# Maxima of cross and self attention: three PSUM banks in turn

**Profile.** How to read it: one execution, slowest core, us unless ns; L and a number is a source line. 1 busy time by engine, 2 the same in 40 slices (tenths; PEclk the granted TensorE clock), 3 DMA queues, 4 the chain that set the end, 5 groups by cost and what they waited for, 6 DMA issues and landing times.

```text
span 1736.8 us, 29516 instructions
## 1 busy us (share of the span) xinstructions
PE 1383.9 (80%) x10550; PEld 614.4 (35%) x10550; DVE 1126.0 (65%) x4007; ACT 921.6 (53%) x1711; POOL 532.9 (31%) x678
## 2 busy tenths in 40 slices
PE   3545666666747899999999999998989999998746
PEld 3434444543322333333333333333333333332222
DVE  2467787775668777857667677767676777662221
ACT  0114454544521356465666666666666666676623
POOL 3153333241282605140423242424242424202010
PEclk9665656567857899999999999999999999999966
DMA  6251203010020102020112121211111212101010
GB/s 215 39 80 28 38 15 42 10 19 6 1 41 10 47 6 57 11 45 10 45 20 40 24 40 24 41 24 40 24 41 24 40 25 37 27 9 24 12 26 6
DMA packets 62194, 56.90 MB, mean 33 GB/s; under 512 B 26099, under 2 KB 56947, under 8 KB 61576
## 3 DMA queue, kind: packets, MB, share of 16 engines
q1 hardware_dynamic: 46544, 35.10, 11.1%
q0 software_dynamic: 14400, 15.66, 4.9%
q10 hardware_dynamic: 1104, 4.26, 0.7%
HBM read 9.06 MB, written 1.05 MB: 6 GB/s over the span
## 4 chain that ended last, share of the span: by engine, by line
PE 45%; DVE 12%; issue 8%; ACT 6%; POOL 4%; DMA 3%; SPq 0%; POOLq 0%; DVEq 0%; ACTq 0%
PE PS L1033 41%; PE PS L1093 4%; DVE minus_max L1737 3%; DMA room<-room 3%; ACT probs L803 2%; DVE cross_minus_max L1912 2%; ACT hidden L810 1%; POOL room L755 1%; DVE ctx_keys_stacked L1734 1%; DVE out_normed L1717 1%; DVE stats L1705 1%; ACT x_normed L791 1%; ACT h_channels L791 1%; POOL x_normed L599 1%; POOL room L603 1%
## 5 line engine op out<-in xcount | busy, mean ns | idle before, releaser
L803 ACT ACTIVATE probs<-PS 128x512 f32<-128x512 f32 x768 | 450.4, 595 | 328.9 <-PE PS L1033 323.0
L1737 DVE TENSOR_REDUCE minus_max<-PS 128x1 f32<-128x512 f32 x512 | 347.2, 687 | 195.3 <-PE PS L1033 192.9
L1033 PE MATMUL PS<-probs,values 128*32 128x256 f32 (+1 forms) x4096 | 275.5, 366 | 1.1 <-ACT probs L867 1.1
L571 POOL TENSOR_TENSOR rstd<-ve,minus_half 128x4 f32<-128x4 f32 x48 | 49.2, 1026 | 734.3 <-DVE ve L1712 734.0
L1734 DVE CUSTOM_DVE_ANT_0 ctx_keys_stacked<-PS,self_bias 128x512 bf16<-128x512 f32 x256 | 172.2, 688 | 98.0 <-PE PS L1033 95.7
L1033 PE MATMUL PS<-room 128*128 128x512 bf16 (+1 forms) x392 | 144.5, 384 | 6.7 <-DVE minus_max L1737 4.0
L810 ACT ACTIVATE hidden<-PS 77x512 f32<-77x512 f32 x192 | 111.9, 592 | 57.7 <-PE PS L1033 57.6
L1033 PEld LDWEIGHTS PS<-probs,values 128*32 128x32 f32 (+1 forms) x4096 | 86.0, 119 | 149.2 <-issue 93.8
L1033 PE MATMUL PS<-ctx_keys_stacked,room 128*128 128x154 bf16 (+1 forms) x640 | 73.9, 238 | 65.4 <-DVE cross_minus_max L1912 32.3
L1912 DVE TENSOR_REDUCE cross_minus_max<-PS 128x4 f32<-128x308 f32 x192 | 90.8, 473 | 43.4 <-PE PS L1033 40.1
L1033 PE MATMUL PS<-k_stacked,q_stacked 48*64 48x64 bf16 (+1 forms) x704 | 88.3, 278 | 34.6 <-issue 11.1
(11 more groups left out here) (220 smaller groups left out, 2444.8 us busy)
## 6 DMA issues: line engine op xcount, KB each, us to landing
room<-qk_parts SPq DMA_DIRECT2D x144, 32.0 KB
k_stacked<-qk_parts POOLq DMA_DIRECT2D x144, 32.0 KB, 3.2
room<-qk_parts POOLq DMA_DIRECT2D x144, 32.0 KB, 3.3
room<-room SPq DMA_DIRECT2D x72, 64.0 KB
room<-room POOLq DMA_DIRECT2D x72, 64.0 KB, 4.6
weights<-in_wpack ACTq DMA_DIRECT2D x1, 3200.0 KB
q_stacked<-qk_parts SPq DMA_DIRECT2D x48, 64.0 KB
k_stacked<-qk_parts SPq DMA_DIRECT2D x48, 64.0 KB
```

The source lines that it names most:

```text
L571: g.tensor_tensor(rstd_[:, :], ve_[:, :], mhalf[:, :], ALU.pow).then_inc(done, 1)
L803: a_.activation(GP[:, 4 * (grp % 2) + p % 4, :], PS[:, EXP_BANK["b_exp", u], :], ACT.Exp).then_inc(S["b_exp"], 1)
L1033: return t_.matmul(o, a, m, start=start, stop=stop, **kw)
L1737: v.tensor_reduce(mneg[:, t, 2 * j + i:2 * j + i + 1], PS[:, bank_a(n, a), :], AX.X, ALU.max, negate=True).then_inc(S["a_used"], 1)
```

**Starting point.**

| what | value |
|---|---|
| time, median of 3 (lowest to highest) | 1738.3 us (1735.97 to 1744.76) |
| profiled execution: time, span | 1738.6 us, 1736.8 us |
| granted TensorE clock, mean over the span | 0.871 |
| TensorE busy (matmul) | 1383.9 us (80%) |
| VectorE busy | 1126.0 us (65%) |
| ScalarE busy | 921.6 us (53%) |
| GpSimd busy | 532.9 us (31%) |
| first and last cross maximum | 695.8 us, 1683.2 us |

**Reference program.**

```python
def _attn(q, k, v, mask):
    s = jnp.einsum('bqhd,bkhd->bhqk', q, k) * scale
    s = jnp.where(mask, s, jnp.finfo(s.dtype).min)
    a = jax.nn.softmax(s, axis=-1)          # over 512 keys, or 77 in cross attention
    return jnp.einsum('bhqk,bkhd->bqhd', a, v)
...
x = x + g_msa * self_out                    # _attn(q, k, v, mask) @ attn_out_W
xc = _ln(x, normc_w) * (1 + sc_x) + sh_x
cross = _attn(qc, kc, vc, cond_kv_mask).reshape(b, s, d) @ co_W
x = x + g_x * cross
xm = _ln(x, norm2_w) * (1 + sc_mlp) + sh_mlp
x = x + g_mlp * (jax.nn.gelu(xm @ mlp_W1 + mlp_b1) @ mlp_W2 + mlp_b2)
```

**Patch.** In the points 35 to 55 of a slot with a cross item, self and cross maxima together take the banks 3, 2, 5 in turn (`MAX_BANK`), and each unit waits for the last user of its bank (`MAX_FREED`). The transposition at point 47 goes to bank 6 (`turn_bank`), and the waits that kept bank 5 for it are dropped; the transposition at point 53, which also uses bank 6, gets a wait for it.

```diff
--- before.py
+++ after.py
@@ -317,9 +317,21 @@
             n, a = (s + 1, p - A_FROM) if p >= A_FROM else (s, 64 - A_FROM + p)
             return (n, a) if item(n)[0] else (None, None)
 
-        def bank_a(n, a):
-
-            return (BANK_B if n == 0 and a < POINTS - A_FROM else BANK_A)[a % 2]
+        MAX_BANK, MAX_FREED, held = {}, {}, {}
+        for s in range(-1, N + 1):
+            turn = 0
+            for p in range(POINTS):
+                units = [("a_used", 64 * n + a) for n, a in (maxima_at(s, p),) if n is not None]
+                if item(s - 1)[0] and p in XA_AT:
+                    units.append(("xa_used", 16 * (s - 1) + XA_AT.index(p)))
+                for kind, u in units:
+                    if item(s - 1)[0] and XA_AT[0] <= p <= XA_AT[-1]:
+                        bank = (BANK_A[1], BANK_A[0], BANK_1)[turn % 3]
+                        turn += 1
+                    else:
+                        bank = (BANK_B if u < POINTS - A_FROM else BANK_A)[u % 2]
+                    MAX_BANK[kind, u], MAX_FREED[kind, u] = bank, held.get(bank)
+                    held[bank] = (kind, u + 1)
 
         EXP_BANK, EXP_FREED, held_b = {}, {}, {}
         for s in range(N + 2):
@@ -346,6 +358,10 @@
         def rotary(n):
 
             return (U[:, 0, :], U[:, 1, :]) if n < 2 else (HB[:, 0, :], HB[:, 1, :])
+
+        def turn_bank(n, half):
+
+            return BANK_1 if n == 0 or half else BANK_2[0]
 
         def unit_a(a):
             return a // 16 % 2, a // 4 % 4, 4 * (a // 32) + a % 4
@@ -941,7 +957,7 @@
                     if item(n)[0] and p == M_TURN[half] + 1:
                         if 2 * n + half:
                             act.wait_ge(half_rows(1 - half), 32 * (n + half))
-                        rows_out(mT, BANK_1, S["a_mTps"], 2 * n + half, S["a_mT"], 24)
+                        rows_out(mT, turn_bank(n, half), S["a_mTps"], 2 * n + half, S["a_mT"], 24)
                 if l1 and p == XM_TURN + 1:
                     rows_out(mTx, BANK_1, S["xa_mTps"], n1, S["xa_mT"])
                 if item(s)[0] and p == 3:
@@ -1132,9 +1148,8 @@
                 if a == 32:
                     pe.wait_ge(S["q_high"], 224 * (n + 1))
                     pe.wait_ge(S["k_high"], 192 * (n + 1))
-                if u >= 2:
-                    pe.wait_ge(S["a_used"], u - 1)
-                mm(PS[:, bank_a(n, a), :], QZs[n % 2][i][:, j, P * t:P * t + P], KSs[n % 2][:, j, :]).then_inc(
+                bank_freed(MAX_FREED["a_used", u])
+                mm(PS[:, MAX_BANK["a_used", u], :], QZs[n % 2][i][:, j, P * t:P * t + P], KSs[n % 2][:, j, :]).then_inc(
                     S["a_ready"], 1)
 
             def values_of(n, grp, part):
@@ -1185,13 +1200,10 @@
                     pe.wait_ge(S["xk_in"], 64 * (n + 1))
                     pe.wait_ge(S["x_in0"], 96 * (n + 1))
                     pe.wait_ge(S["x_in"], 96 * (n + 1))
-                if u:
-                    pe.wait_ge(S["xa_used"], 16 * n + u)
-                if XA_AT[u] > M_TURN[0] and XA_AT[u - 1] < M_TURN[0] and item(n + 2)[0]:
-                    pe.wait_ge(S["a_mT"], 2 * (n + 2) + 1)
+                bank_freed(MAX_FREED["xa_used", 16 * n + u])
                 for jj in range(2):
                     j = 2 * quarter + jj
-                    ins = mm(PS[:, BANK_1, 2 * NC * jj:2 * NC * jj + 2 * NC], QX[:, j, P * t:P * t + P],
+                    ins = mm(PS[:, MAX_BANK["xa_used", 16 * n + u], 2 * NC * jj:2 * NC * jj + 2 * NC], QX[:, j, P * t:P * t + P],
                              KCZ[:, j, :, :].rearrange("p i n -> p (i n)"))
                 ins.then_inc(S["xa_ready"], 1)
 
@@ -1427,11 +1439,9 @@
                 if n is not None:
                     maxima_of(n, a)
                 if item(s + 1)[0] and p == M_TURN[0]:
-                    if l1:
-                        pe.wait_ge(S["xa_used"], 16 * n1 + sum(x < p for x in XA_AT))
                     if s + 1:
                         pe.wait_ge(S["a_mT"], 2 * (s + 1))
-                    parts_turned(m3h[:, 0], BANK_1, S["a_m"], 2 * (s + 1), S["a_mTps"], 24)
+                    parts_turned(m3h[:, 0], turn_bank(s + 1, 0), S["a_m"], 2 * (s + 1), S["a_mTps"], 24)
                 if item(s)[0] and p == M_TURN[1]:
                     if l1:
                         pe.wait_ge(S["c1_x"], n1 + 1 + B)
@@ -1517,6 +1527,8 @@
                 if l3:
                     if p == 53:
                         pe.wait_ge(S["c2_xn"], 4 * order2("front", n3) + 4)
+                        if n3 >= 2:
+                            pe.wait_ge(S["a_mT"], 2 * (s + 1) + 1)
                         turned(front_banks(n3)[0], lambda t: front_norm(n3)[0][:, t, :], S["c2_xnT"])
                     if p == 55:
                         pe.wait_ge(S["c2_h"], order2("front", n3) + 1)
@@ -1731,10 +1743,10 @@
 
                     if 64 * n + a >= 2:
                         dve.wait_ge(S["a_used"], 64 * n + a - 1)
-                    v.tensor_tensor_reduce(biased[:, a % 2, :], PS[:, bank_a(n, a), :], MB[:, t, :], 1.0, TAKEN, ALU.add, ALU.max,
+                    v.tensor_tensor_reduce(biased[:, a % 2, :], PS[:, MAX_BANK["a_used", 64 * n + a], :], MB[:, t, :], 1.0, TAKEN, ALU.add, ALU.max,
                                            mneg[:, t, 2 * j + i:2 * j + i + 1]).then_inc(S["a_used"], 1)
                     return
-                v.tensor_reduce(mneg[:, t, 2 * j + i:2 * j + i + 1], PS[:, bank_a(n, a), :], AX.X, ALU.max,
+                v.tensor_reduce(mneg[:, t, 2 * j + i:2 * j + i + 1], PS[:, MAX_BANK["a_used", 64 * n + a], :], AX.X, ALU.max,
                                 negate=True).then_inc(S["a_used"], 1)
 
             def over_sums(chain, bank, half, k, ON_, rec_):
@@ -1910,7 +1922,8 @@
                         t, quarter = u // 4, u % 4
                         dve.wait_ge(S["xa_ready"], 16 * n1 + u + 1)
                         v.tensor_reduce(mnegx[:, t, 4 * quarter:4 * quarter + 4],
-                                        PS[:, BANK_1, 0:4 * NC].rearrange("p (j n) -> p j n", n=NC), AX.X,
+                                        PS[:, MAX_BANK["xa_used", 16 * n1 + u], 0:4 * NC].rearrange(
+                                            "p (j n) -> p j n", n=NC), AX.X,
                                         ALU.max, negate=True).then_inc(S["xa_used"], 1)
                     if p == XA_AT[15] + 1:
                         dve.wait_ge(S["xa_used"], 16 * n1 + 16)
```

**Predicted.** TensorE was taken to set the pace where the change acts. 45 stops at about 0.4 us make 18 us, two thirds of it, 12 us, reaching the end: 1726 us predicted, range 1714 to 1738 us.

**Effect.** New time over old: 0.9885, so faster.

Over five runs each, the median fell from 1738.64 us (1735.97 to 1746.32) to 1724.54 us (1718.29 to 1729.72). The ratio of the times is 0.9885, with a 95% interval from 0.9862 to 0.9909. The two medians alone would give 0.9919, which lies above that interval. The five runs of the kernel before were rather short ones: its median in the later sets was 1743.37 us (19 runs) and 1744.16 us (7 runs). The profiled execution of the changed kernel took 1724.54 us, with a span of 1722.5 us.

The account below looks back on a forecast made before the run.

Parts of the forecast that it names:

- The main cause: Cross maxima matmuls on TensorE: each waits for the reduction three places back, not the previous cross unit's, losing about 0.4 us per stop.
- That TensorE sets the pace: Where the change acts, TensorE was taken as the largest part of the chain that ended last, though it also stops for VectorE.
- The size of one stop: TensorE's wait before a cross matmul: about 0.4 us of the 0.93 us idling shown goes, about 0.5 us stays.
- The discount: Only two thirds of 18 us, 12 us, reaches the end; some stops reappear before a later unit or behind ScalarE.
- the number of waits: Cross matmuls waiting for the preceding cross unit's reduction: 45 stops, 32.3 us together; at about 0.4 us each, 18 us gained.
- The moved transposition counted as nothing: Point 47 leaving bank 5 drops one small wait per slot; the next cross unit waits for a later self reduction; net nothing.
- The way to the other side: Late VectorE stops TensorE ahead of self scores feeding ScalarE; 45 stops growing 0.2 us each would give 1747 us.

**Why the prediction was right.**

**The main cause is shown.** A cross unit's matmul now waits for the reduction three units back, the self maximum, in place of the cross unit before it. In a middle slot the three stops of TensorE went from 0.86, 0.94 and 1.05 us to 0.47, 0.55 and 0.67 us. With the old wait alone restored, and the three banks kept, the stops were 0.94, 1.02 and 1.10 us and the median was 1750.44 us, 0.39% above the kernel before.

**That TensorE sets the pace** was right for the slot as a whole, though not in every part of it (see below). A shorter stop showed in the length of the slot: 532.10 / 6 = 88.7 us before and 523.30 / 6 = 87.2 us after, both at full clock. The Trainium skill, page "Perfetto Trace Analysis", section "Optimization Strategy", reads the same gap repeating on the engine that should be saturated as a possible sign that there isn't enough SBUF or PSUM for the next tile. This case agrees, with 0.86, 0.94 and 1.05 us in slot after slot, but the third bank by itself bought nothing; the wait had to be loosened with it.

**The size of one stop** was right: about 0.4 us of each would go and the rest stay, as VectorE is behind by more than one short reduction. Measured were 0.38 to 0.39 us. For nine of the 45 it was too small. They lie in the last slot, where no self maxima stand between the cross units. There eight matmuls waited 0.57 us and one 0.93 us for the reduction just before them, 5.5 us in all, and with two more banks the nine stops became a single one of 0.89 us. TensorE's timeline at the end of that run of units, before and after:

```profile
1679.72 0.44 PE L1033 MATMUL PS<-ctx_keys_stacked,room 128*128 128x154 bf16 x2 [0.57 <-DVE cross_minus_max L1912]
...
1680.74 0.44 PE L1033 MATMUL PS<-ctx_keys_stacked,room 128*128 128x154 bf16 x2 [0.57 <-DVE cross_minus_max L1912]
...
1681.75 0.44 PE L1033 MATMUL PS<-ctx_keys_stacked,room 128*128 128x154 bf16 x2 [0.57 <-DVE cross_minus_max L1912]
```

```profile
1663.35 0.57 PE L1049 MATMUL PS<-ctx_keys_stacked,room 128*128 128x154 bf16 x6
1664.28 2.40 DVE L1924 TENSOR_REDUCE cross_minus_max<-PS 128x4 f32<-128x308 f32 x6
...
1664.82 1.21 PE L1049 MATMUL PS<-ctx_keys_stacked,room 128*128 128x154 bf16 x6 [0.89 <-DVE cross_minus_max L1924]
```

Three cross units run off together, and six reductions stand back to back, 2.40 us. From the first to the last cross matmul the last slot took 20.4 us before and 15.0 us with the change.

**The discount** was right in kind, and in the middle slots in size. The prediction gave 18 us for all stops and let two thirds of it, 12 us, reach the end, since some stops would turn up again before a later unit. The third stop of a middle slot did. From stop to stop the kernel before took 5.08 and 4.08 us (matmuls at 1173.71, 1178.79 and 1182.87), the changed one 4.69 and 4.08 us (1165.42, 1170.11 and 1174.19). So the second stop's 0.39 us was won, and the third's 0.38 us was not. Between the second and the third stop VectorE worked without a break, 5.07 of 5.10 us before and 4.77 of 4.80 us with the change, so there VectorE set the pace (columns of the two rows, before and after: stretch, its length, busy time of PE, PEld, DVE, ACT and POOL with numbers of instructions, granted clock, DMA share, GB/s):

```profile
1177.70:1182.80 5.10, 3.18 (x27) 1.04 (x26) 5.07 (x18) 2.34 (x4) 1.01 (x1) 1.00 0.01 2
```

```profile
1169.40:1174.20 4.80, 3.51 (x28) 1.08 (x28) 4.77 (x17) 2.38 (x4) 1.01 (x1) 1.00 0.01 3
```

**The mis-sized term is the number of waits.** The prediction's sum was 45 stops at about 0.4 us. The 45 are those that show as idle time of the matmuls. Shorter ones don't show there, as the duration on record of the matmul ahead covers them, and the prediction left them out. The matmul behind a slot's first cross unit started 0.52 us after the matmul ahead of it, 0.06 us after the end of the cross reduction at 1244.64. With the change it started after 0.21 us, while that reduction still ran. Before, and then the changed kernel in its second profile:

```profile
1244.16 0.48 DVE L1912 TENSOR_REDUCE cross_minus_max<-PS 128x4 f32<-128x308 f32 x1 [0.19 <-PE PS L1033]
1244.18 0.38 PE L1033 MATMUL PS<-k_stacked,room 128*128 128x512 bf16 x1
...
1244.70 0.31 PE L1033 MATMUL PS<-ctx_keys_stacked,room 128*128 128x154 bf16 x2
```

```profile
1237.18 0.48 DVE L1924 TENSOR_REDUCE cross_minus_max<-PS 128x4 f32<-128x308 f32 x1 [0.33 <-PE PS L1049]
1237.20 0.38 PE L1049 MATMUL PS<-k_stacked,room 128*128 128x512 bf16 x1
...
1237.41 0.30 PE L1049 MATMUL PS<-ctx_keys_stacked,room 128*128 128x154 bf16 x2
```

Three such places of this slot became 0.31, 0.30 and 0.09 us shorter, 0.7 us together. With about 0.8 us from the first two stops, less 0.14 us by which the slot's first cross unit came later (why was not isolated), that is most of the 1.45 us by which the slot shrank (88.65 to 87.20 us).

**How much reached the end.** Each kernel was profiled twice, and in one profile of each all middle slots ran at full clock. Of these two, the changed kernel's is 3.4 us shorter in the three slots ahead of the middle (280.24 to 276.85), 8.8 us in the six middle slots (532.10 to 523.30) and 8.2 us from there to the end (249.00 to 240.83), 20.4 us together. At the end the two clocks differ a little, 0.87 before and 0.89 with the change. In the changed kernel's other profile the granted clock fell to 0.50 for about 3 us in each middle slot, which made the six 533.28 us long and hid their gain; the kernel before shows the same fall in two middle slots of its second profile, so it doesn't belong to the change alone.

The forecast of 1726 us came near the measured median of 1724.54 us, 14.1 us below the one before, and that closeness is partly luck. The gain of 12 us on which it rests was too small: it left out the short waits and sized the last slot's stops too low. In the very execution of 1724.54 us the fallen clock made the six middle slots 10.0 us longer than in the other profile (533.28 against 523.30 us), while what lies ahead of the change was 6.2 us shorter than in the kernel before, by chance (669.28 against 675.46 us, and 676.22 us in the changed kernel's other profile). And the first five runs of the kernel before were rather short ones: its median was 1743.37 and 1744.16 us in two later sets, the changed kernel's 1721.46 us in a second set. Between single executions a few us more or less come from the clock: that part, with almost the same work, took from 669.28 to 677.96 us over eight profiles.

**The moved transposition counted as nothing**: right, as alone it gave a ratio of 1.0007 (0.9986 to 1.0029).

**The way to the other side**, that self maxima held back by cross reductions would stop TensorE, did not show: TensorE's waits that end with a cross reduction fell from 32.3 us in 45 stops to 0.9 us in one.

**What to carry to other kernels.**

When a unit waits for the reduction just ahead of it, count how far the consumer would be if the wait pointed one unit further back; the difference of the two reductions' ends, read from the timeline, is what each stop will lose. Then measure from stop to stop: where the consumer (here VectorE) works without a break between two of them, the second one's gain is given back. And look for waits too short to show as idle time, in the distance from one matmul's start to the next. Look apart at the first and last slots of a pipeline, where the other work that hid a single bank is missing. And cut the span at the same events in both traces before believing a total: two profiles alone put the gain in the wrong place here, and a second profile of each unaltered kernel showed it.

**What the runs showed of the hardware.**

The granted clock fell to half, about 3 us long, behind the same stop ahead of a slot's first cross unit in some executions and not in others of one and the same program. The changed kernel had it in six of six middle slots and then in none (in the same slot, the stops were 1.34 and 1.33 us), the kernel before in none and then in two. Over all six profiles without filling it was 12 of 36 middle slots. In the changed kernel such a slot was about 1.6 us longer (88.8 against 87.2 us). The Trainium skill, page "TensorE: Matmul & The Clock Gate", section "Part 1: The HAM clock gate", says that the window in which the chip watches TensorE's activity is free-running and that the point of change differs between runs. These traces agree in the second: the fall came in one execution and not in another. With five matmuls in the gap, no middle slot in two profiles (12 slots) showed the fall. That fits a cure, but two of the profiles without filling had no fall either, so it isn't proven to be one. Nor do the timings prove a further gain: the interval with the gap filled, 0.9811 to 0.9863, touches that of the change, 0.9862 to 0.9909, and lies within that of its second set of runs, 0.9855 to 0.9942, only in part.
